# Moving the value bias, holding eight more sums in SBUF and reordering gathers and weight slots in an eight-core transformer layer

**Profiler page.** How to read it: one execution, slowest core, us unless ns; L and a number is a source line. 1 busy time by engine, 2 the same in 40 slices (tenths; PEclk the granted TensorE clock), 3 DMA queues, 4 the chain that set the end, 5 groups by cost and what they waited for, 6 DMA issues and landing times.

```text
span 1429.3 us, 19388 instructions; the slowest of 8 cores (1413.0 to 1429.3 us)
## 1 busy us (share of the span) xinstructions
PE 1253.0 (88%) x6352; PEld 559.0 (39%) x6352; DVE 859.8 (60%) x1061; ACT 606.8 (42%) x665; POOL 178.6 (12%) x202
## 2 busy tenths in 40 slices
PE   3999999999999999999998967899978899888800
PEld 1444444444444444444443545443323333333300
DVE  5986766666676676667532546233443554667794
ACT  2433333333333333333233646544546776766610
POOL 1000000000000000000001043144430000022265
PEclk9999999999999999999999988999999999999955
DMA  9977777677767777776877056344899950575233
GB/s 284 316 277 210 227 227 233 226 225 237 224 222 236 229 224 233 228 232 217 224 130 115 8 96 100 57 119 137 258 211 190 181 144 15 89 155 152 99 154 147
DMA packets 57233, 260.44 MB, mean 182 GB/s; under 512 B 7024, under 2 KB 7056, under 8 KB 52144
## 3 DMA queue, kind: packets, MB, share of 16 engines
q1 hardware_dynamic: 34560, 184.60, 40.0%
q0 software_dynamic: 22576, 74.60, 25.4%
HBM read 274.90 MB, written 25.17 MB: 210 GB/s over the span
## 4 chain that ended last, share of the span: by engine, by line
PE 69%; DMA 14%; DVE 6%; issue 6%; ACT 4%; POOL 1%; DVEq 0%; SPq 0%; ACTq 0%; POOLq 0%
PE PS L270 44%; PE PS L442 6%; PE PS L428 5%; PE PS L405 5%; PE PS L292 4%; DMA AR<-xeo 3%; DMA AR<-proj_w,c_perm 3%; ACT AR L780 2%; DVE AR L622 2%; DMA AR<-wq 2%; DMA AR<-xT,c_perm 2%; PE PS L383 2%; DMA AR<-y 2%; PE PS L308 1%; DMA AR<-wk 1%
## 5 line engine op out<-in xcount | busy, mean ns | idle before, releaser
L270 PE MATMUL PS<-AR 128*128 128x512 bf16 x3200 | 694.2, 380 | 32.1 <-DVE AR L489 27.9
L270 PEld LDWEIGHTS PS<-AR 128*128 128x128 bf16 x3200 | 312.7, 98 | 413.1 <-issue 39.5
L690 ACT ACTIVATE AR<-AR 128x1024 bf16<-128x1024 f32 x192 | 202.7, 1056 | 417.1 <-PE PS L270 404.4
L535 DVE TENSOR_TENSOR AR<-AR 128x512 bf16<-128x512 f32 x176 | 121.8, 692 | 145.6 <-PE PS L270 137.2
L780 ACT ACTIVATE AR<-PS 128x1024 bf16<-128x1024 f32 x128 | 124.4, 1021 | 83.4 <-PE PS L428 82.6
L428 PE MATMUL PS<-AR 128*128 128x512 bf16 x512 | 123.5, 380 | 27.8 <-ACT AR L780 20.2
L530 DVE TENSOR_TENSOR AR<-AR 128x512 f32<-128x512 f32 x176 | 121.8, 692 | 40.2 <-DVE AR L536 21.4
L405 PE MATMUL PS<-AR 128*128 128x512 bf16 x512 | 117.4, 383 | 7.3 <-DVE AR L637 6.2
L536 DVE TENSOR_TENSOR AR<-AR 128x512 bf16<-128x512 f32 x176 | 120.5, 685 | 0.0
L442 PE MATMUL PS<-AR 128*128 128x512 bf16 x512 | 115.7, 379 | 1.0 <-DVE AR L614 1.0
L637 DVE SCALAR_TENSOR_TENSOR AR<-PS,AR 128x512 f32<-128x512 f32 x64 | 47.3, 748 | 97.4 <-PE PS L405 77.9
(11 more groups left out here) (92 smaller groups left out, 997.6 us busy)
## 6 DMA issues: line engine op xcount, KB each, us to landing
AR<-conv_w SPq DMA_DIRECT2D x192, 768.0 KB, 5.4
AR<-ffn POOLq DMA_DIRECT2D x23, 1024.0 KB, 19.0
AR<-xeo SPq DMA_DIRECT2D x16, 1026.0 KB, 15.7
y<-AR SPq DMA_DIRECT2D x16, 512.0 KB
AR<-y SPq DMA_DIRECT2D x16, 512.0 KB, 10.4
AR<-wq POOLq DMA_DIRECT2D x1, 2048.0 KB, 25.3
AR<-wk POOLq DMA_DIRECT2D x1, 2048.0 KB, 16.9
AR<-wv POOLq DMA_DIRECT2D x1, 2048.0 KB, 16.5
```

What stands on the lines that cost most here:

```text
L270: mm = t.matmul(M.bank((c % 2) * 4 + j), u, M.V[:, g * 4 + k, j, :], start=first and not again, stop=(i == LAST[c] and k == 3 and not more))
L535: v.tensor_add(M.Uf[:, i % 2, 2, :], M.tsum, w[:, 2, :])
L690: s.activation(M.Uf[:, i % 2, 0:2, :], M.wstage[:, i % 3, 0:2, :], AF.Identity).then_inc(S['act_u'], 1)
```

**Old kernel.**

| measure | value |
|---|---|
| median of the timed runs | 1435.15 us |
| the profiled execution's own time | 1430.88 us |
| its span, slowest of 8 cores | 1429.3 us (the others from 1413.0) |
| TensorE busy in the span | 1253.0 us (88%) |
| VectorE, ScalarE busy | 859.8 us, 606.8 us |
| TensorE busy, 836 to 912 us (attention, second part) | 51.76 of 76 us, clock 0.87 |
| TensorE busy, 1015 to 1073 us (end of the projection) | 47.84 of 58 us, DMA share 0.96 |
| TensorE busy, 1250 to 1300 us (feed-forward, half 1) | 42.36 of 50 us, DMA share 0.71 |
| y written and read back | 16 transfers of 512 KB each way |

**Task.**

```python
def attn(inputs, ...):                       # (1, 8192, 4096)
    x = conv(inputs, conv_w, 3 taps) + conv_b          # -> 3072 columns
    q, k, v = split(x, 3)                               # 1024 each
    qh, kh, vh = q @ wq + bq, k @ wk + bk, v @ wv + bv  # 16 heads of 64
    p = softmax(causal(qh / 8 @ kh.T))                  # blocks of 128 tokens
    o = (p @ vh) @ wo + bo
    return o @ proj_w + proj_b                          # back to 4096 columns

def ffn(x):                                  # columns permuted, 16 heads of 256
    t = x[:, perm].reshape(-1, 16, 256)
    t = gelu(t @ up) @ down                             # 256 -> 1024 -> 256 per head
    return t[:, argsort(perm)]

x = layernorm(x + attn(x)); x = layernorm(x + ffn(x))
```

**Modification.** The value bias is added where the attention's output leaves PSUM: four ScalarE instructions with a bias column take the place of one without, and the fill 'b', its copy and its addition go. The sums of pairs 24 to 31 are written to places 23 to 16 of R, so that y holds eight pairs instead of sixteen; the places' mean and factor are applied earlier, in loops 4 to 11 of the feed-forward part (`centre`). The first three residual gathers follow all 32 gathers of projection rows. The order of projection rows in SBUF and the slots of the feed-forward weights change, and with them the points at which the weights are loaded.

```diff
-WSLOT = (0, 1, 2, 3, 6, 7, 8, 4, 5)
+WSLOT = (5, 4, 0, 1, 2, 3, 6, 7, 8)
...
+    def sum1(self, p):
+        if p < 16:
+            return self.R[:, p, :, :]
+        if p < 24:
+            return self.s1[(p - 16) % 3]
+        return self.R[:, 47 - p, :, :]
...
-PWORD = tuple(range(8, 16)) + tuple(range(8)) + tuple(range(16, 32))
+PWORD = tuple(range(24, 32)) + tuple(range(24))
...
-            seq += turn[:2] + ([('b', 0, 0)] if it == 8 else []) + [('w', it - 8, 0)] + turn[2:3]
+            seq += turn[:2] + [('w', it - 8, 0)] + turn[2:3]
...
-            for mo in range(8):
-                for kc in range(8):
-                    mm = t.matmul(M.PS[:, bank, mo:mo + 1], M.wo[:, kc, mo * 128:(mo + 1) * 128],
-                                  M.c_bvb[:, kc:kc + 1], start=(kc == 0), stop=(kc == 7))
...
+    def centre(n):
...
+        v.tensor_sub(r, r, two(M.mean[:, hf, :])).then_inc(S['dve_n'], 1)
...
         v.tensor_mul(r, r, two(M.rstd[:, hf, :])).then_inc(S['dve_n'], 1)
...
     def norm(n):
+        if n not in normed:
+            centre(n)
...
+        if 4 <= n < 12:
+            centre(n + 12)
...
-        s.activation(M.o[:, hg * 4:(hg + 1) * 4, b * 128:(b + 1) * 128],
-                     M.obank(), AF.Identity).then_inc(S['act_o'], 1)
+        for j in range(hg * 4, hg * 4 + 4):
+            op = s.activation(M.o[:, j, b * 128:(b + 1) * 128], M.obank()[:, j % 4, :],
+                              AF.Identity, bias=M.c_bv[:, j:j + 1])
+        op.then_inc(S['act_o'], 1)
...
-    for n in range(12):
+    for n in range(32):
         turn(n)
     for p in range(3):
         residual(p)
-    for n in range(12, 32):
-        turn(n)
...
     for p in range(3, 32):
         residual(p)
-        if p in (23, 28):
-            g.wait_ge(S['pe_pj'], 40)
-            weights((p - 23) // 5)
-    g.wait_ge(S['pe_pj'], 48)
+        if p == 6:
+            g.wait_ge(S['pe_f'], NF)
+            weights(0)
+        if p == 29:
+            for n in range(3):
+                g.wait_ge(S[f'yst{n}'], 16 * (2 if n == 2 else 3))
+            g.wait_ge(S['act_sq'], 24)
+            weights(1)
+    g.wait_ge(S['pe_pj'], 56)
     weights(2)
     weights(3)
...
-    for p in range(16, 32):
+    for p in range(16, 24):
...
-    for n in range(16, NT):
-        if n < NR:
-            y.wait_ge(S['pe_dn'], n - 11)
-        if n >= NR:
-            y.wait_ge(S[f'sct{(n - NR) % 8}'], 32 * ((n - NR) // 8 + 1))
+    for n in range(NR, NT):
+        y.wait_ge(S[f'sct{n - NR}'], 32)
```

More of the change, by code:

```diff
@@ L39 @@
         'pe_o', 'act_o',
-        'dve_bvwo',
         'pwg0', 'pwg1', 'pwg2', 'xs0', 'xs1', 'xs2', 'yst0', 'yst1', 'yst2',
@@ L102, in __init__ @@
         self.c_bv = sb("c_bv", [128, 8], F32)
-        self.c_bvb = sb("c_bvb", [128, 8], BF16)
-        self.c_bvt = sb("c_bvt", [128, 8], F32)
-        self.c_bvwo = sb("c_bvwo", [128, 8], F32)
         self.c_bo = sb("c_bo", [128, 8], F32)
@@ L149, in __init__ @@
         self.xstage = f32(AR, 40960, 3, 2, 513)
-        self.s1 = f32(AR, 32768, 3, 2, 512)
+        self.s1 = [f32(AR, o, 2, 512) for o in (32768, 33792, 47104)]
         self.s1bf = bf(AR, 48144, 2, 2, 512)
@@ L193, in dram @@
                     for n in range(2)]
-        self.y = nc.dram_tensor("y", [H, 128, 2, 512], F32, kind="Internal")
+        self.y = nc.dram_tensor("y", [8, 128, 2, 512], F32, kind="Internal")
     def bank(self, b):
@@ L199, in pw @@
     def pw(self, n):
-        return self.pwq[:, (n // 8 + 2) % 4, :, (n % 8) * 128:(n % 8 + 1) * 128]
+        return self.pwq[:, n // 8, :, (n % 8) * 128:(n % 8 + 1) * 128]
+    def sum1(self, p):
[4 more added lines that the diff above has]
+        return self.R[:, 47 - p, :, :]
     def fbank(self, f):
@@ L245 @@
 FTURN = tuple(f for f, e in enumerate(FILL) if e[0] == 'p')
-FBIAS = FILL.index(('b', 0, 0))
 def tensor_prog(t, M, S):
@@ L298, in fill @@
                                  M.pwstage[:, a % 3, k * 128:(k + 1) * 128], M.c_ident[:, :])
-        elif kind == 'b':
+        else:
             t.wait_ge(S['wld'], 64)
-            for mo in range(8):
-                for kc in range(8):
-                    mm = t.matmul(M.PS[:, bank, mo:mo + 1], M.wo[:, kc, mo * 128:(mo + 1) * 128],
-                                  M.c_bvb[:, kc:kc + 1], start=(kc == 0), stop=(kc == 7))
-        else:
             t.wait_ge(S['act_o'], 16 if b else 8)
@@ L512, in vector_prog @@
             v.tensor_scalar_mul(M.c_bqs[:, :], M.c_bq[:, :], 0.125).then_inc(S['dve_const'], 1)
-            v.tensor_copy(M.c_bvb[:, :], M.c_bv[:, :]).then_inc(S['dve_const'], 1)
         if c == 0:
@@ L571, in vector_prog @@
                       M.ptbank.bitcast(I32)).then_inc(S['dve_pt'], 1)
-        if it == 8:
-            v.wait_ge(S['act_f'], FBIAS + 1)
-            v.tensor_add(M.c_bvwo[:, :], M.c_bvt[:, :], M.c_bo[:, :]).then_inc(S['dve_bvwo'], 1)
     two = lambda ap: ap.unsqueeze(1).broadcast_to([128, 2, 512])
@@ L592, in fin_rstd, with norm @@
         v.reciprocal(rstd, rstd).then_inc(S['dve_f'], 1)
-    def norm(n):
+    n_norm, normed = 0, {}
+    def centre(n):
+        nonlocal n_norm
         hf = n // 16
         r = M.R[:, n % NR, :, :]
-        if n < 16:
-            v.wait_ge(S['dve_s1'], 2 * n + 2)
+        if n < NR:
+            v.wait_ge(S['dve_s1'], 2 * (n if n < 16 else 47 - n) + 2)
         else:
-            v.wait_ge(S[f'yl{n % 8}'], 16 * (n // 8 - 1))
+            v.wait_ge(S[f'yl{n % 8}'], 16)
         v.wait_ge(S['dve_f'], 4 * hf + 4)
         v.tensor_sub(r, r, two(M.mean[:, hf, :])).then_inc(S['dve_n'], 1)
-        v.wait_ge(S['dve_n'], 2 * n + 1)
+        v.wait_ge(S['dve_n'], n_norm + 1)
         v.tensor_mul(r, r, two(M.rstd[:, hf, :])).then_inc(S['dve_n'], 1)
+        n_norm += 2
+        normed[n] = n_norm
+    def norm(n):
+        if n not in normed:
+            centre(n)
         if n >= 4:
             v.wait_ge(S['pe_up'], 4 * (n - 3))
-        v.wait_ge(S['dve_n'], 2 * n + 2)
-        v.tensor_copy(M.yp[:, n % 4, :, :], r).then_inc(S['dve_yp'], 1)
+        v.wait_ge(S['dve_n'], normed[n])
+        v.tensor_copy(M.yp[:, n % 4, :, :], M.R[:, n % NR, :, :]).then_inc(S['dve_yp'], 1)
     def add(n):
@@ L629, in vector_prog @@
         v.wait_ge(S[f'xs{p % 3}'], 32 * (p // 3 + 1))
[L630 to L636, removed]
+        dst = M.sum1(p)[:, j, :]
+        if j == 0 and 19 <= p < 24:
+            v.wait_ge(S[f'yst{(p - 16) % 3}'], 16 * ((p - 16) // 3))
+            v.wait_ge(S['act_sq'], p - 2)
         v.scalar_tensor_tensor(dst, M.bank(i % 4), M.xstage[:, p % 3, j, 512:513],
@@ L694, in scalar_prog @@
     half(23)
-    s.wait_ge(S['dve_const'], 2)
+    s.wait_ge(S['dve_const'], 1)
     def fill(f):
@@ L713, in fill @@
                               AF.Identity)
-        elif kind == 'b':
-            op = s.activation(M.c_bvt[:, :], bk[:, 0:8], AF.Identity)
-        else:
-            s.wait_ge(S['dve_bvwo'], 1)
-            op = s.activation(M.ao[:, a, cols], bk, AF.Identity, bias=M.c_bvwo[:, a:a + 1])
+        else:
+            op = s.activation(M.ao[:, a, cols], bk, AF.Identity, bias=M.c_bo[:, a:a + 1])
         op.then_inc(S['act_f'], 1)
@@ L765, in scalar_prog @@
             s.wait_ge(S['pe_st'], p - 1)
-        src = M.R[:, p, :, :] if p < 16 else M.s1[:, p % 3, :, :]
+        src = M.sum1(p)
         s.activation(M.s1bf[:, p % 2, :, :], src, AF.Identity)
@@ L872, in gpsimd_prog @@
     g.wait_ge(S['pe_pj'], 64)
-    weights(4)
-    weights(5)
+    for n in range(4, 8):
+        weights(n)
     g.wait_ge(S['dve_s1'], 64)
[L876 to L880, removed]
     weights(8)
@@ L912, in sync_prog @@
         y.dma_start(M.wstage[:, i % 3, :, :], M.conv_w[c, g, :, :, :]).then_inc(wst[i % 3], 16)
-    for p in range(16, 32):
+    for p in range(16, 24):
+        n = (p - 16) % 3
         y.wait_ge(S['dve_s1'], 2 * p + 2)
-        y.dma_start(M.y[p - 16, :, :, :],
-                    M.s1[:, p % 3, :, :]).then_inc(S[f'yst{p % 3}'], 16)
-    y.wait_ge(S['pe_pj'], 64)
+        y.dma_start(M.y[p - 16, :, :, :], M.s1[n]).then_inc(S[f'yst{n}'], 16)
     for n in range(3):
-        y.wait_ge(S[f'yst{n}'], 16 * (6 if n == 1 else 5))
-    for n in range(16, NT):
-        if n < NR:
-            y.wait_ge(S['pe_dn'], n - 11)
-        if n >= NR:
-            y.wait_ge(S[f'sct{(n - NR) % 8}'], 32 * ((n - NR) // 8 + 1))
+        y.wait_ge(S[f'yst{n}'], 16 * (2 if n == 2 else 3))
+    for n in range(NR, NT):
+        y.wait_ge(S[f'sct{n - NR}'], 32)
         y.dma_start(M.R[:, n % NR, :, :],
```

**After the run.** The kernel now needs 0.93% less time.

The changed kernel takes 1420.06 us (median of 4 runs, 1417.0 to 1422.4); the kernel before took 1433.41 us beside it. The ratio is 0.9907, with a 95% interval of 0.9887 to 0.9927: 13.4 us, or 0.9%, faster. The profiled execution took 1422.4 us, with a span of 1420.9 us on its slowest core.

What follows compares the result with a forecast made beforehand. The prediction saw three limits: TensorE held by the attention's bias fill, late residual gathers in the projection, and late returning sums in the feed-forward part. 11 - 1 + 4 + 3 = 17 us gave 1418 us, range 1407 to 1428 us.

Steps and rivals of the forecast that it cites:

- the bias fill: Attention's second half: its 64 one-column matmuls hold TensorE 9.6 us, all on the chain; removal should give that back.
- slow products behind it: Attention, after the fill: the next product takes 3.57 us at a fallen clock; about 2 us to gain.
- the longer evictions: Attention: four evictions of 128 columns take 1.1 us, 0.5 us more per iteration; 1 us charged in all.
- the 6.2 us of waiting: End of projection: TensorE lost 6.2 us as residual gathers landed late behind weight loads and stores; 4 us expected back.
- a remainder left for the second weight load: End of projection: the second load still stands before the last two gathers, a reservation beside the 4 us expected back.
- The fear that the early load would hold pair 7: Projection: the first weight load, moved earlier, may now delay pair 7; no separate size given.
- earlier centring: Feed-forward: subtraction and multiplication done beforehand let VectorE reach the first scatter 2.4 us earlier; 3 us gained.
- an earlier scatter means an earlier return: Feed-forward: TensorE waited 7.0 us while sums came back behind scatters; reaching the first scatter earlier should give 3 us.
- an attention term: Attention's second half: some 11 us from removing the fill and its slow products, less 1 us for evictions.
- a feed-forward term: Feed-forward part: 3 us, from VectorE reaching the first scatter 2.4 us earlier.
- a projection term: End of projection: 4 us back, with half the stores gone and one load moved into a quiet stretch.

**Why the prediction was right, and where its terms were not.**

**The total.** Forecast were 1418 us in a range of 1407 to 1428 us; that is 17 us less than before; measured were 1420.06 us against 1433.41 us, 13.4 us less, ratio 0.9907 (0.9887 to 0.9927). The main cause is that three kinds of traffic no longer meet TensorE's path: residual gathers ahead of projection rows in the attention, with a bias fill beside them, and weight loads and stores beside the last residual gathers in the projection. With all of these put back and the rest of the change kept, the kernel took 1434.56 us against 1430.64 us for the kernel before, ratio 1.0019 (0.9978 to 1.0059), and nothing of the gain was left.

**Attention: forecast 10 us net, measured 6.7 us on the mean of the cores (91.7 to 85.0 us).** Forecast were 9.6 us from the bias fill and 2 us from slow products behind it, less 1 us for the longer evictions. The step that failed is the reading that all of the fill's 9.6 us lay on the path, for its own sake. Only the four cores of one die (cores 0 to 3) had that standstill. On the other four the fill took 1.75 us, and the same time went into a wait for a projection row behind six residual gathers, 5.15 us on core 4. The gathers put back alone cost 4.7 us on the mean, the fill put back alone 4.8 us, and both together 6.6 us: each hides part of the other. (Five profiled executions with the changed attention gave 84.4 to 85.8 us.) On cores that did not stand still the change left 81.3 us, and the stretch took 85.9 us with the fill back, 89.9 us with the gathers back and 89.3 us with both: there the wait for the late row hides the fill entirely. Had the fill been taken out by itself, the gathers would have kept most of the time: that state, with the gathers back and no fill, took 89.7 us of the 91.7 before. The four evictions took 1.16 us instead of 0.61, as forecast (1.1 us). What held the gain below 10 us was another standstill: on cores 0 to 3 TensorE waited 2.4 to 4.9 us for ScalarE at the end of the attention, and on core 0 the granted clock after it was 0.83 (911.4 to 928.1 us), so that 64 products took 16.7 us instead of the 14.0 us of core 4, whose clock was 1.00. Cores 4 to 7 had none of it and gained 10.0 us (91.3 to 81.3 us); cores 0 to 3 gained 3.4 us.

**Projection: forecast 4 us, measured 7.6 us (138.5 to 130.9 us), the mechanism right and the term too small.** It was sized as part of the 6.2 us of waiting, with a remainder left for the second weight load. No remainder was left: with the change the projection took 130.9 us on every core, with TensorE busy for 40.00 of 40 us near its end on core 0. Gathers do come late behind the second load (VectorE waits 2.27 us for one), but TensorE has results to spare in four banks. The first load put back to its late place alone left 131.1 us, and the eight extra stores alone 130.9 us. Both, with the second load one pair earlier, gave 138.3 us. So it takes the meeting: one gather, the second behind the weight load, was then used only 14.8 us after its issue (1034.93 to 1049.70 us). Which of the two loads' places counts there was not run. The Trainium skill says under "DMA: Bandwidth & Descriptors", Two DMAs through the same engine are not ordered, that descriptors within one queue of one DMA engine start in order; this gather, issued 2.1 us behind the load (1032.80 us) and that late, agrees with it. The fear that the early load would hold pair 7 did not come true: the projection has no stall there.

**Feed-forward: forecast 3 us from earlier centring, which has no such worth.** Without it the part took 283.6 us against 283.8, and the kernel took 1413.70 us, a ratio to the kernel before of 0.9851 (0.9775 to 0.9927) that overlaps the change's own. The step that failed is that an earlier scatter means an earlier return. The scatter did come 2.65 us earlier after the addition (1.74 instead of 4.39 us), but the returning sum's transfer then took 11.4 us from its issue to its use on core 4 instead of 9.3 us (1234.82 to 1246.18, and 1242.76 to 1252.10 us), with a DMA share of 0.95 in the one and 0.91 in the other. On the mean of the eight cores the transfer took 11.4 instead of 10.1 us and the stretch from the start of the scaling to the transfer's issue, in which the scatter lies, 8.4 instead of 7.6 us, so that 0.5 of the 2.7 us were left. The 2.4 us by which the part is shorter than before (286.2 to 283.8 us) stay without a shown cause; with attention, loads and stores back it took 287.4 us in spite of the early centring. Every other run with the change's early centring has 283.0 to 285.5 us.

**What stays open.** Undoing one half alone brought back its stage, but not the kernel's time: with both attention parts back the kernel took 1421.22 us and with the loads and stores back 1419.74 us, though the stages grew by 6.6 and 7.4 us. The mean span of the cores (median of the runs) went from 1405.2 to 1410.7 and to 1408.1 us, and with both halves to 1418.9 us. In the profiled executions of these two the convolution, which no edit touches, was 2.2 and 2.6 us shorter than in that of the changed kernel (722.6 and 722.2 against 724.8 us), so part of the rest is spread between executions; where the remainder goes was not followed. In the five profiled executions with the changed attention its second part took 88.0 to 90.8 us on one die, the one on which ScalarE stood still, and 80.4 to 82.3 us on the other; the metric sees the slowest core alone.

That the total came out near is in part luck: an attention term 3.3 us too high and a feed-forward term of 3 us whose mechanism brought the data only 0.5 us earlier stood against a projection term 3.6 us too low and 2.4 us of feed-forward time without a shown cause.

**What to carry to other kernels.**

Look at the same place on every core before pricing a wait: a standstill on four cores and a DMA wait on the other four can be the same microseconds, and taking out one alone shows the other. On one queue, transfers that nobody needs yet go behind those that someone waits for, and bulk loads go where no gather follows closely. Before pricing an earlier transfer, look at how busy the DMA engines are at its new place: here, at a share of 0.95, a trigger 2.7 us earlier brought the data 0.5 us earlier.

**What the runs showed of the hardware.**

A short run of small instructions stood still here for a reason that no semaphore shows. Before the change, the fill of 64 one-column matmuls took about 1.75 us on four cores and lost 5.3 to 7.2 us more to "issue" (no wait that the profile shows) on the others. In each run the four cores concerned are those of one die (cores 0 to 3, or 4 to 7), but not always the same die: cores 0 to 3 before, cores 4 to 7 when both attention parts were back (6.9 to 8.0 us). With the fill alone back it lost at most 0.9 us on any core. With the fill gone, ScalarE stood still at the end of the attention instead, on cores 0 to 3 after the change and on cores 4 to 7 with the late first load or with the stores back; TensorE's wait for it was 2.4 to 5.8 us.

The Trainium skill says under "Runtime: NRT & Kernel Launch", Instruction fetch mechanics, that each engine's sequencer fetches its instructions by DMA in blocks while it runs, and that this is mostly hidden. The traces record transfers of a kind called instruction: near the fill before the change one of 16 KB took 0.90 us on core 3, inside the standstill of 6.7 us, and one of 16 KB took 0.95 us on core 4, where nothing stood still. So no longer fetch is recorded where the engine stood. The gaps may still be waits for such fetches, and then they are not hidden, but no run here shows what the engine waited for.
